# Second node stage of a graph kernel: row sums and residual in PSUM on TensorE, table rows scaled on ScalarE, two pairs of chunks in flight

## What was changed

VectorE's work on a pair is cut in two parts, and one turn holds the second part (b) of the pair before and the first part (a) of the present pair. The division by the weight sum is replaced: X times the weight sum is added to the table sums in PSUM by TensorE, and the first norm works on that scaled row. TensorE also adds beta (as three bf16 parts), X and the first norm's rows in PSUM, so the second norm starts from PSUM. TensorE's turn is: add X times weight sum; add beta and X; wait for the first norm's rows (`s_y1`) and add them; then the table sums of the next pair, with the weight sums and degrees in matmuls of their own (four of 28 columns per chunk). On VectorE the chunks no longer alternate by operation, and dependent operations follow each other with `link`, which waits for the one just issued. ScalarE writes the staged rows in 14 activations of 48 values per chunk, at the end of its turn. SyncE's order of loads and stores stays as it is. Semaphores of other stages are shared in places, with constants added to their waits.

```diff
@@ buffers @@
-        stg = [A1[:, 2800 + 1008 * s:2800 + 1008 * s + NCOL].rearrange("p (j c) -> p j c", c=H) for s in range(2)]
         small = [A1[:, 4900 + 16 * a:4900 + 16 * a + CH] for a in range(8)]
 
         rows_ = [ybuf, tbuf]
         sqrs = [sbuf_, ubuf]
         sums = [small, [A1[:, 5100 + 16 * a:5100 + 16 * a + CH] for a in range(8)]]
+
+        yrow, wsq, sqb, stg = ([A1[:, NCOL * (2 * a + s):NCOL * (2 * a + s + 1)] for s in range(2)] for a in range(4))
+        sma = [[A1[:, 5376 + 16 * (6 * s + a):5376 + 16 * (6 * s + a) + CH] for a in range(6)] for s in range(2)]
+        smb = [[A1[:, 5568 + 16 * (4 * s + a):5568 + 16 * (4 * s + a) + CH] for a in range(4)] for s in range(2)]
+        betas, oneP = A1[:, 5700:5724].bitcast(BF16), A1[:, 5730:5794].bitcast(BF16)
+        brest, bpart = A1[:, 5800:5848], A1[:, 5850:5898].bitcast(BF16).rearrange("p (a c) -> p a c", a=2)
...
@@ SyncE: only the form of the copy changes @@
             def store_a(c, s):
                 sp.wait_ge(s_n1, c * 1 + 1)
-                sp.dma_start(tab2v[:, bass.ds(c * CH, CH), :], stg[s]).then_inc(s_t2[s], 16)
+                sp.dma_start(tab2v[:, bass.ds(c * CH, CH), :], stg[s].rearrange("p (j c) -> p j c", c=H)).then_inc(s_t2[s], 16)
             load_a(0, 0)
             load_a(1, 1)
             with sp.Fori(0, NC // 2 - 1) as q:
...
@@ ScalarE @@
-            def nodes1(q):
-                c = q * 2
-                for s in range(2):
-                    act.wait_ge(s_deg, c + s + 1)
-                    act.activation(sums[s][5], sums[s][4], ACT.Sqrt).then_inc(s_dst, 1)
-                norms2(c * 2 + NC, c * 2 + NC + 1)
-                norms2(c * 2 + NC + 2, c * 2 + NC + 3)
-
             def v3(b, n=CH):
                 return b[:, 0:n * H].rearrange("p (j c) -> p j c", c=H)
-            turns(act, NC // 2, nodes1)
+
+            def nodes1(q, a=True, b=True):
+                c = q * 2
+                for s in range(2 if b else 0):
+                    act.wait_ge(s_mb, c - 1 + s)
+                    act.activation(sqb[s], stg[s], ACT.Square, scale=H ** -0.5).then_inc(s_qb, 1)
+                for s in range(2 if a else 0):
+                    act.wait_ge(s_ca, c + 1 + s)
+                    act.activation(sma[s][4], sma[s][5], ACT.Sqrt)
+                    act.activation(wsq[s], yrow[s], ACT.Square, scale=H ** -0.5).then_inc(s_qa, 1)
+                def root(sm, n):
+                    act.wait_ge(s_va, n)
+                    act.activation(sm[2], sm[1], ACT.Sqrt, bias=epsc if sm in smb else 0.0).then_inc(s_sd, 1)
+                for s in range(2 if b else 0):
+                    root(smb[s], q * 4 - 1 + s)
+                for s in range(2 if a else 0):
+                    root(sma[s], q * 4 + 1 + s)
+                for s in range(2 if b else 0):
+                    act.wait_ge(s_xo, c - 1 + s)
+                    for j in range(CH):
+                        tick(q)
+                        cast = act.activation(stg[s][:, j * H:(j + 1) * H], X[:, bass.ds((c - 2 + s) * CH + j, 1), :].rearrange("p a c -> p (a c)"),
+                                              ACT.Copy, scale=smb[s][3][:, j:j + 1])
+                    cast.then_inc(s_n1, 1)
+            nodes1(0, b=False)
+            nodes1(1)
+            with act.Fori(2, NC // 2) as q:
+                nodes1(q)
+            nodes1(NC // 2, a=False)
...
@@ TensorE @@
-            def sum1(q):
-                for s in range(2):
-                    pe.wait_ge(s_ld[s], q * 64 + 64)
-                    if is_reg(q) or q > 0:
-                        pe.wait_ge(s_sum, q * 2 + s - 1)
+            def sum1(c, s):
+                pe.wait_ge(s_ld[s], c * 32 - s * 32 + 64)
+                if is_reg(c) or c > 1:
+                    pe.wait_ge(s_ca, c - 1)
+                tick(c)
+                for k in range(TABLES):
+                    pe.matmul(psum[:, 2 * s, 352:352 + 2 * CH], ident[:, :],
+                                   aload[s][k].rearrange("p (j c) -> p j c", c=C1)[:, :, H:C1], start=k == 0, stop=k == TABLES - 1)
+                for h in range(2):
+                    half = slice(h * CH // 2 * C1, (h + 1) * CH // 2 * C1)
+                    for k in range(TABLES):
+                        mm = pe.matmul(psum[:, 2 * s + h, 0:CH // 2 * H], ident[:, :],
+                                  aload[s][k][:, half].rearrange("p (j c) -> p j c", c=C1)[:, :, 0:H], start=k == 0, stop=False)
+                mm.then_inc(s_agg, 1)
+
+            def halves(b, h):
+                return b[:, h * NCOL // 2:(h + 1) * NCOL // 2]
+
+            def nodes1(q, a=True, b=True, more=True):
+                c = q * 2
+                for s in range(2 if a else 0):
+                    pe.wait_ge(s_wx, c + 1 + s)
+                    for h in range(2):
+                        mm = pe.matmul(psum[:, 2 * s + h, 0:CH // 2 * H], ident[:, :], halves(wsq[s], h), start=False, stop=True)
+                    mm.then_inc(s_zd, 1)
+                for s in range(2 if a else 0):
+                    if b:
+                        pe.wait_ge(s_mb, c - 1 + s)
                     tick(q)
                     for h in range(2):
-                        half = slice(h * CH // 2 * C1, (h + 1) * CH // 2 * C1)
-                        for k in range(TABLES):
-                            mm = pe.matmul(psum[:, 2 * s + h, 0:CH // 2 * C1], ident[:, :], aload[s][k][:, half],
-                                           start=k == 0, stop=k == TABLES - 1)
-                    mm.then_inc(s_agg, 1)
-            turns(pe, NC // 2, sum1)
+                        to = psum[:, 4 + 2 * s + h, 0:NCOL // 2]
+                        pe.matmul(to, oneP, betas.unsqueeze(1).to_broadcast([P, CH // 2, H]), start=True, stop=False)
+                        pe.matmul(to, ident[:, :], X[:, bass.ds((c + s) * CH + h * (CH // 2), CH // 2), :], start=False, stop=False)
+                for s in range(2 if a else 0):
+                    pe.wait_ge(s_y1, c + 1 + s)
+                    for h in range(2):
+                        mm = pe.matmul(psum[:, 4 + 2 * s + h, 0:NCOL // 2], ident[:, :], halves(yrow[s], h), start=False, stop=True)
+                    mm.then_inc(s_r1, 1)
+                for s in range(2 if more else 0):
+                    sum1(c + 2 + s, s)
+            sum1(0, 0)
+            sum1(1, 1)
+            nodes1(0, b=False)
+            with pe.Fori(1, NC // 2 - 1) as q:
+                nodes1(q)
+            nodes1(NC // 2 - 1, more=False)
+            nodes1(NC // 2, a=False, more=False)
...
@@ VectorE @@
-            def chain1(q, s):
-                c = q * 2 + s
-                y, sq, sm = rows_[s], sqrs[s], sums[s]
-                js = bass.ds(c * CH, CH)
...
+            note(V.tensor_scalar(brest, vecs[1], 1.0, None, ALU.mult))
+            link(V.tensor_copy(bpart[:, 0, :], vecs[1]))
+            link(V.tensor_tensor(brest, brest, bpart[:, 0, :], ALU.subtract))
+            link(V.tensor_copy(bpart[:, 1, :], brest))
+            link(V.tensor_tensor(brest, brest, bpart[:, 1, :], ALU.subtract))
+            note(V.memset(oneP, 1.0))
+            note(V.tensor_scalar(betas[0:64, :], bpart[0:64, 0, :], 1.0 / 64, None, ALU.mult))
+            note(V.tensor_scalar(betas[64:96, :], bpart[64:96, 1, :], 1.0 / 32, None, ALU.mult))
+            note(V.tensor_scalar(betas[96:128, :], brest[96:128, :], 1.0 / 32, None, ALU.mult))
+            own.renew()
+
+            def row_mean(c, s):
+                dve.wait_ge(s_r1, c + 1)
+                link(V.tensor_reduce(halved(smb[s][1]), plain(s), AX.X, ALU.add))
+                link(V.tensor_scalar(smb[s][0], smb[s][1], 1.0 / H, None, ALU.mult))
+                wait(dve, s_t2[s], (c - s) * 8)
+                tick(c)
+                V.tensor_tensor(stg[s].rearrange("p (h j c) -> p h j c", h=2, c=H), plain(s),
+                                halved(smb[s][0]).unsqueeze(3).to_broadcast([P, 2, CH // 2, H]), ALU.subtract).then_inc(s_mb, 1)
+                note(V.reciprocal(smb[s][3], sma[s][4]))
+
+            def weighted(c, s):
                 dve.wait_ge(s_agg, c + 1)
-                V.tensor_scalar(halves(sm[4]), t[:, :, :, H + 1], 1.0, None, ALU.max).then_inc(s_deg, 1)
-                v = step(V.tensor_scalar(halves(sm[0]), t[:, :, :, H], 1e-8, None, ALU.max))
-                yield
-                need(v)
-                v = step(V.reciprocal(sm[0], sm[0]))
-                yield
-                need(v)
-                v = step(V.tensor_tensor(y.rearrange("p (h j c) -> p h j c", h=2, c=H), t[:, :, :, 0:H],
-                                         halves(sm[0]).unsqueeze(3).to_broadcast([P, 2, CH // 2, H]), ALU.mult))
-                yield
-                need(v)
-                dve.sem_inc(s_sum)
-                v = step(V.tensor_tensor(v3(y), v3(y), X[:, js, :], ALU.add))
-                yield
-                dve.wait_ge(s_dst, c + 1)
-                need(step(V.reciprocal(sm[5], sm[5])))
-                need(v)
```

(166 more changed lines are left out.)

## The computation

```python
tot = segment_sum(mj, src)
agg = segment_sum(msg, src) / clip(tot, 1e-8, None)[:, None]
x1 = h + agg
x1 = (x1 - mean(x1)) / sqrt(var(x1) + 1e-5) * gamma + beta   # _L1_gnn_ref
x = layernorm(h + x1)                                          # h: x before the layer
...
ci = rsqrt(maximum(out_deg, 1.0))
msg = features[src] * ci[src][:, None]                         # rows of the next layer's table
```

## Where the time went without the edit

| | before |
|---|---|
| median of 3 runs | 3886.15 us (3884.63 to 3889.3) |
| the profiled execution | 3886.88 us, its span 3884.7 us |
| DVE busy over the span | 2548.3 us (66%) |
| PE busy over the span | 2022.4 us (52%) |
| ACT busy over the span | 585.6 us (15%) |
| first to last start of the stage's table sums | 1846.1 to 2170.9 us |
| 1906 to 2042 us: DVE busy, PE busy, ACT busy | 132.42, 64.21, 25.76 of 136 us |

### One profiled run, no edit

One profiled execution on the slowest core, in us unless ns is written; L12 is line 12 of the kernel. 1 busy time (PEld: TensorE's weight loads), 2 busy tenths in 40 slices (PEclk: granted clock), 3 DMA queues, 4 the chain that ended last, 5 costly groups with the idle time before them and its releaser, 6 DMA issues.

```text
span 3884.7 us, 65424 instructions
## 1 busy us (share of the span) xinstructions
PE 2022.4 (52%) x16733; PEld 1703.4 (44%) x16734; DVE 2548.3 (66%) x6874; ACT 585.6 (15%) x1260; POOL 1857.6 (48%) x1973
## 2 busy tenths in 40 slices
PE   3657999920077777773444222344688622333610
PEld 2446899920055555563322122334577522233300
DVE  6454555578867667773899855555777555556788
ACT  1300000035522212111111100000233200000121
POOL 0257776610068888887000177777100177777000
PEclk9755555555555666776777655555555555555855
DMA  3734444311177788995444111111011111111023
GB/s 106 250 111 119 119 119 104 93 56 53 64 145 129 142 154 150 172 167 78 153 146 146 55 19 19 18 19 18 18 30 28 31 19 19 19 19 18 2 43 56
DMA packets 593860, 313.53 MB, mean 81 GB/s; under 512 B 481512, under 2 KB 547095, under 8 KB 593784
## 3 DMA queue, kind: packets, MB, share of 16 engines
q1 hardware_dynamic: 499144, 266.59, 25.2%
q0 software_dynamic: 94080, 45.66, 10.5%
q10 hardware_dynamic: 560, 0.40, 0.0%
HBM read 185.76 MB, written 126.71 MB: 80 GB/s over the span
## 4 chain that ended last, share of the span: by engine, by line
DVE 17%; DMA 12%; issue 11%; POOL 5%; PE 4%; ACT 2%; DVEq 1%; POOLq 1%; ACTq 0%; SPq 0%
DMA A<-tab,idx 11%; POOL A L716 4%; PE psum L1304 2%; DVE A L1794 2%; DVE A L1791 2%; DVE A L1785 1%; DVE A L1802 1%; DVE X L1802 1%; PE psum L1352 1%; ACT A L951 1%; POOL idx L706 1%; ACT X L1058 1%; DVE ACC L2101 1%; DVE A L2047 1%; DVE A L2050 1%
## 5 line engine op out<-in xcount | busy, mean ns | idle before, releaser
L716 POOL DMA_INDIRECT A<-tab,idx x1176 | 1140.0, 969 | 424.6 <-issue 285.8
L807 POOL DMA_INDIRECT agg<-ACC x392 | 614.2, 1567 | 152.6 <-issue 133.2
L1742 DVE TENSOR_TENSOR ACC<-ACC,psum 128x98 f32 (+5 forms) x1176 | 357.5, 304 | 373.0 <-PE psum L1187 189.5
L1187 PE MATMUL psum<-A 128*128 128x49 f32 x2320 | 522.2, 414 | 70.3 <-DVE A L1715 44.3
L1187 PEld LDWEIGHTS psum<-A 128*128 128x128 f32 x2320 | 505.2, 330 | 87.2 <-DVE A L1715 57.1
L1304 PE MATMUL psum<-A,oneh 128*128 128x48 bf16 x6960 | 346.6, 214 | 363.0 <-DVE A L1732 363.0
L1304 PEld LDWEIGHTS psum<-A,oneh 128*128 128x128 bf16 x6960 | 323.6, 116 | 376.5 <-issue 360.4
L706 POOL COPY idx<-gsrc 128x4 int32 (+1 forms) x294 | 60.1, 204 | 723.2 <-DMA tab<-A 365.6
L1301 PE MATMUL psum<-oneb,oneh 128*128 128x1 bf16 x1160 | 176.5, 179 | 379.7 <-DVE A L1732 379.6
L1301 PEld LDWEIGHTS psum<-oneb,oneh 128*128 128x128 bf16 x1160 | 137.9, 119 | 391.5 <-issue 340.5
L1285 PE MATMUL psum<-ACC,ident 128*128 128x350 f32 x448 | 162.8, 530 | 208.1 <-DMA ACC<-agg 206.5
(11 more groups left out here) (281 smaller groups left out, 3618.1 us busy)
## 6 DMA issues: line engine op xcount, KB each, us to landing
agg<-A SPq DMA_DIRECT2D x196, 200.0 KB, 2.6
ACC<-agg SPq DMA_DIRECT2D x112, 350.0 KB, 5.2
A<-srcrow SPq DMA_DIRECT2D x49, 512.0 KB
A<-tab,idx POOLq DMA_INDIRECT x1176, 2.5
tab<-ACC SPq DMA_DIRECT2D x49, 324.0 KB, 2.2
tabh<-oneh SPq DMA_DIRECT2D x28, 504.0 KB, 2.9
A<-relrow SPq DMA_DIRECT2D x49, 256.0 KB
ACC<-tabh SPq DMA_DIRECT2D x15, 720.0 KB
```

Of the source, the lines that this page charges most:

```text
L716: pool.indirect_dma_start(to(g * Q + k), None, table[:, :], bass.IndirectOffsetOnAxis(ap=idx[:, g, k:k + 1], axis=0)).then_inc(s_ga[g * Q ...
L807: pool.indirect_dma_start(aggs[k][:, :], bass.IndirectOffsetOnAxis(ap=tgt[o][:, k:k + 1], axis=0), osum[o][:, k, 0:C1], None, compute_op=A ...
L1187: mm = pe.matmul(psum[:, 2 * g + k // 2, at:at + C0], oneh0[:, g * Q + k, tile[w]], gat[:, g * Q + k, 0:C0], start=True, stop=True)
L1742: link(V.tensor_tensor(a, a, ps, ALU.add))
```

## On the chip

Change in run time: +4.8%.

| | before | after |
|---|---|---|
| median | 3886.82 us (4 runs) | 4071.93 us (4 runs, 4068.93 to 4073.76) |
| ratio to before | | 1.0475, 95% interval 1.0457 to 1.0493 |
| span of the profiled execution | 3884.7 us | 4072.0 us |
| DVE busy | 2548.3 us (66%) | 2483.6 us (61%) |
| PE busy | 2022.4 us (52%) | 2181.7 us (54%) |

The change makes the kernel 185 us slower, although VectorE has 65 us less to do. From the first table sums of the stage to the first index copy of the next layer's gathers it was 1846.11 to 2202.25 us before, 356 us, and is 1848.11 to 2399.10 us now, 551 us.

A forecast was written before the change was run, and what follows sets the result against it. A ring through all engines was to bound the stage: twelve turns of 42.3 us (508), first turn about 30, last pair's rest about 32, 570 against 342 us, so 228 us more: 4114 us, range 4045 to 4195.

The forecast's parts named there:

- a ring through all engines: One turn of the stage, from table sums through VectorE, ScalarE, stores and loads to sums: 42.3 us against 24.4.
- VectorE's part up to the last variance and ScalarE's root: After a pair's table sums: eleven passes at 0.85 us plus 2.1 us, 11.5 us, then the square root 0.5 us.
- The 28 casts: ScalarE's casts at the end of its turn: 0.24 us each, near 6.7 us in all.
- From staged rows to the next sums: Stores and next loads up to TensorE's next sums: 7.6 us, taken from the kernel before.
- The sums: TensorE's table sums of a pair: 12.0 us plus about 4 us for sixteen small records.
- The small matmuls of weight sums and degrees: Sixteen small records on TensorE within a pair's sums: 0.2 to 0.34 us each, about 4 us.
- The large ones: TensorE's main table-sum matmuls of a pair, 336 of 350 columns: 12.0 us.
- Twelve long turns: Turns of the stage that have the full length, as the first two pairs are loaded early: 12 x 42.3 = 508 us.
- The first turn: The stage's opening turn, outside the twelve long ones: about 30 us.
- The stage: All fourteen pairs: 570 us against 14 x 24.4 = 342 us before, so 228 us more.
- Saving four of fourteen passes: VectorE's passes per chunk: four fewer at 0.77 us spacing, 6.2 us per pair, 86 us over fourteen pairs.
- The forecast's way to about 3800 us: Rival case: next pair's loads and sums ready in time, VectorE stays the limit, four passes come off; chance of faster 0.03.

## Looking back

### Why the prediction was right, and which of its terms were off

The main cause, shown: the change closes a ring through all engines. SyncE issues the loads of a pair only behind two stores, these stores now wait for casts at the end of the following turn, and TensorE does the sums only just before VectorE uses them. With the loads moved ahead of the stores alone, the kernel took 3937.93 us, 126 us less than the change on the same chip (ratio to the kernel before 1.0151 against 1.0475). With the sums moved ahead of the wait for the first norm's rows as well, it took 3887.76 us (ratio 1.0017), so these two places in the order hold 176 of the 185 us. With the sums moved alone, it took 4160.72 us (ratio 1.0726).

The forecast said that the change makes the turn such a ring, and added up its pieces. The steps, one by one, on a turn that was forecast at 42.3 us and has a mean of 39.94 us (the one read below is 39.09):

- VectorE's part up to the last variance and ScalarE's root were forecast at 12.0 us. The trace has 11.48 us to the first cast. Right.
- The 28 casts were estimated at 6.7 us from the lengths of 14 and of 672 values. They took 6.42 us. With half of them left out the kernel took 4028.23 us, 36 us less, so they do lie on the path. Right.
- From staged rows to the next sums the distance of the kernel before, 7.6 us, was carried over. It was 7.94 us. Right, and it is the step on which the forecast hangs: the loads do go out behind the stores.
- The sums were forecast at 16 us and took 13.25 to 14.83 us, 14.13 in the mean. This term was sized too high, and it is most of the 2.4 us by which the turn was. The small matmuls of weight sums and degrees were put at 4 us a pair, 0.2 to 0.34 us a record. From their start to that of the next ones they took 1.70 + 0.81 = 2.5 us: eight records in 1.70 us behind the gap (1991.66 to 1993.36) and the eight of the second chunk in 0.81 us, 0.10 each (2000.82 to 2001.63). The large ones, put at 12.0 us, took 11.6 us.
- Twelve long turns were forecast, and the trace has twelve of about 39.9 us, from 1887.64 to 2366.88. The first turn was forecast at 30 us and was 24.36 us (1863.28 to 1887.64), as its loads had been there all along and its sums took 11.0 us.
- The stage was forecast 228 us longer and is 195 us longer (551.0 less 356.1). Of this miss 28 us are the turn's (12 x 2.36) and 6 us the first turn's. What the forecast left out of the stage, the first pair's own table sums above all, nearly cancels (15.2 us now, 14.2 before). The kernel got only 187 us longer by the spans. Of the 8 us left, 5.25 us are the clearing of the accumulators (16.23 us on VectorE), which begins 3.75 us ahead of the next layer's first index copy now and began 1.50 us behind it before; VectorE's first operation of that layer follows it at once (at 2411.61 now, at 2220.01 before). The forecast had left out what follows the stage; where the other 2 to 3 us come from is open.
- Saving four of fourteen passes was forecast to be worth 6.2 us a pair if VectorE stayed the limit. Busy time fell by 4.6 us, from about 23.8 us a pair (132.42 / 136 of 24.42) to 19.2 us (231.06 us in 482, at 40 a turn). Even with the loads ahead of the stores and the sums ahead of the wait for rows, where the mean turn was 25.09 us, none of it showed: 18.8 us of a turn of 24.51 us were TensorE's program from the matmuls of X times weight sum to the first chunk's rows, and VectorE waited 2.29 and 1.42 us for it. The forecast's way to about 3800 us, with the loads in time and VectorE as the limit, did not see this second ring: loads and sums in time were not enough.

The forecast of 4114 us is 42 us above the measured time: 28 us from the turn, most of it the sums, 6 us from the first turn and 8 us from what follows the stage.

That a matmul behind a waiting one does not overtake is what makes TensorE's place of the sums matter: in the kernel with the loads moved ahead alone, the sums start at 2013.03, behind the last of the rows begun at 2008.89, although their loads had gone out from 1990.34 to 1997.52, and a load took 3.7 us from issue to landing. By the Trainium skill, "TensorE: Matmul & The Clock Gate", section "Step-by-step: what each phase is for", matmuls stay in program order and only weight loads are pulled ahead; the trace agrees.

### What to carry to other kernels

When work is put one turn later, follow every semaphore that it feeds: a store that moves a turn back drags along each load that stands behind it in the same engine's program. Before counting saved passes, walk once around the whole turn, through each engine's program order, and add up the pieces; the ring, not the busiest engine, was the limit here. Issue loads ahead of stores that wait for results, and mend the load order before the consumer's order: moving the consumer ahead alone cost 97 us here.

### What the runs showed of the hardware

- Closing a gap pays twice on TensorE. The 48 records of a pair's sums took 13.25 and 14.77 us behind idle gaps of 8.4 and 8.5 us (granted clock 0.83 and 0.75, a mix of the levels 1.2 and 2.4 GHz), and 11.0 us where the rows' matmuls ran right ahead of them (1.00, that is 2.4 GHz). Over the stage the means are 14.13 and 11.60 us, 2.5 of the 10.7 us by which the turn got shorter with early loads; in two of twelve turns the sums took 13.3 us even so (0.82). By the Trainium skill, "TensorE: Matmul & The Clock Gate", section "What's actually happening", the throttled state is the default and activity releases it; the trace agrees, since eight small records after the gap took 1.88 us and the eight of the next chunk 0.97 us.
- An operation of VectorE that waits for the one just ahead starts later than one that does not. The reduction at 2007.72 us and the small operation linked to it at 2008.60 are 0.88 us apart, while a product (X times the weight sums) at 2006.94 and the reduction behind it, which waits for no operation of VectorE just issued, are 0.78 us apart, so the wait costs 0.10 us. Where an increment of another semaphore (`tick`) stood between two linked operations, another 0.25 to 0.26 us of idle time stood ahead of the second (2006.94, 2014.72). This was so in the 24 passages inside the loop, and in none of the 4 outside it, where there is no `tick` and no value from a register; no run takes these two apart. By the Trainium skill, "VectorE: DVE Perf Modes", section "The DRAIN you can't avoid", a semaphore after each operation costs nothing extra; the trace agrees for the increment alone, as the product at 2006.94 raises a semaphore too, and the 0.10 us stand where the next operation also waits for it.
- A cast of 128x48 on ScalarE with a scale of its own took 0.23 us from start to start. A whole chunk in fourteen of them is 3.2 us, against 0.76 us for one operation on the same 672 values.
